# A comparison on VectorE that waits for GpSimd: incidence transposition and layer-norm shift in a two-layer graph kernel

## The chip, the cores and the metric

The kernel runs on one core of a Trainium2 chip. Five engines work side by side, each with an instruction queue of its own that runs strictly in the order in which it was written: TensorE (PE in the profile; its weight loads are shown apart as PEld), VectorE (DVE), ScalarE (ACT), GpSimd (POOL) and SyncE (SP), which here only issues DMAs. They are held together by semaphores: an instruction waits until a counter has reached a value, and adds one to another when it is done. The metric is the device time of one launch in microseconds (us).

## The reference

There are 16 samples, each with 512 nodes of 256 features (`x`) and a 512x512 adjacency `adj`, mostly zeros. Two layers follow each other, each with a residual and a layer norm:

```python
# layer 0: hypergraph convolution twice, with a layer norm between
H  = (adj != 0);  w = first row of adj
Dn = 1 / (H @ w);  Be = 1 / H.sum(axis=nodes)
conv(v, W, b) = Dn * (H @ (Be * (H.T @ (v @ W.T)))) + b
h = relu(conv(x, W1, b1));  h = layer_norm(h) * gamma + beta
x = layer_norm(x + (conv(h, W2, b2) + x))
# layer 1: attention weights from x, then three hops
e = leaky_relu(sj + si.T + ab);  T = rows of (adj * exp(e)) divided by their sums
out = relu(x @ Wk0 + T @ x @ Wk1 + T @ T @ x @ Wk2 + bk)
x = layer_norm(x + out)
```

All of it is float32. The kernel splits each operand of a large product into a rounded high part and the remaining low part (`_hi`, `_lo`) and adds the products of the parts.

## The kernel before, in words

The whole program is written out by hand, engine by engine, in one function with nested helpers. A prologue (`layer0`) loads and prepares the weights and computes layer 0 of sample 0. Then come 16 rounds, `body(r, ...)`: round r computes layer 1 of sample r, interleaved with layer 0 of sample s = r + 1 and the second half of the last hop of sample r - 1. The round's order is written once per engine, and the queues meet only at semaphores. Rows of 128 nodes are the tiles, four per sample; TensorE accumulates in eight banks of PSUM (`ps`).

At the end of a round VectorE runs `residual_sum(s)`: four sums into `resid` (L884), their statistics (L888) and six short instructions (L864 to L874, in `moments`) that end in `var_eps0`. GpSimd's `power_sum(s)` raises it to the power -1/2 (L440, `rstd0`) and multiplies it with the negative mean (L442, `shift0`). In the next round ScalarE's `normalise_X` makes the four pieces of X from `resid`, `shift0` and `rstd0` (L517), and TensorE transposes X (`transpose_X`, L1196).

Behind `residual_sum(s)` VectorE's queue holds `transpose_incidence(s + 1)` (L781): one comparison of the transposed adjacency `adjT` with zero (L786) makes `incT`, 128x2048 numbers, and two short instructions make the edge weights. Then the next round begins with `edges`: from TensorE's counts it makes `nodes_of` (L795) and its inverse `Be` (L797), and then, four times, `edge_lo` (L800) from ScalarE's `edge_hi` (L507). ScalarE writes `edge_hi` after the four pieces of X. TensorE's order at the beginning of a round is `gather1(s)`, the second half of the last hop of sample r - 1, `transpose_X(r)`, `scatter1(s)`. In round 0 there is no last hop yet. `scatter1` needs `incT`, the edge weights, `edge_hi` and `edge_lo`; nearly all matmuls are issued in the helper `product` (L1099). GpSimd's next work after `shift0` is `prepare_resid` (L414), once X is done.

The lines of GpSimd and of ScalarE in question:

```python
def power_sum(s):                                            # GpSimd
    eng.wait_ge(sum_moments, 6 * (s + 1))
    eng.tensor_tensor(rstd0[:, :], var_eps0[:, :], minus_half[:, :], ALU.pow).then_inc(rstd0_ready, 1)
    eng.wait_ge(rstd0_ready, s + 1)
    eng.tensor_tensor(shift0[:, :], neg_mean0[:, :], rstd0[:, :], ALU.mult).then_inc(shift0_ready, 1)

def normalise_X(r):                                          # ScalarE
    eng.wait_ge(shift0_ready, r + 1)
    for t in range(NT):
        eng.activation(X[:, t, :], resid[:, t, :], ACT.Identity, bias=shift0[:, t:t + 1], ...)
```

`wait(eng, semaphore, count)` issues a wait only where the count is above zero.

Of the kernel before, what the change touches and what calls it, by code (L numbers as in the profile page):

```python
# [6 lines left out]
def resnorm_hypergraph_attention_kernel(  # L7
# [55 lines left out]
    with ctx:  # L63
# [3 lines left out]
        def sem(name):  # L67
            return ctx.enter_context(nc.semaphore(name))
# [191 lines left out]
        shift0_ready = sem("shift0_ready")  # L260
# [55 lines left out]
        def wait(eng, semaphore, count):  # L316

            if not isinstance(count, int) or count > 0:
                eng.wait_ge(semaphore, count)
# [370 lines left out]
        def _(eng):  # L690
            def low(dst, src, high, done):

                eng.tensor_tensor(dst, src, high.bitcast(f32), ALU.subtract).then_inc(done, 1)  # L693
# [87 lines left out]
            def transpose_incidence(s):  # L781

                eng.wait_ge(adjT_ready, 4 * (s + 1))
                wait(eng, scatter2_psum, 2 * s)
                wait(eng, scatter1_psum, 4 * s)
                eng.tensor_scalar(incT[:, :, :], adjT[:, s % 2, :, :], 0.0, None, ALU.not_equal).then_inc(incT_ready, 1)  # L786
                w_col = adjT[:, s % 2, :, 0:1]
                eng.tensor_copy(edge_hi[:, :, D:D + 1], w_col).then_inc(w_hi_ready, 1)
                eng.wait_ge(w_hi_ready, s + 1)
                low(edge_hi[:, :, D + 1:DE], w_col, edge_hi[:, :, D:D + 1], w_ready)  # L790
# [178 lines left out]
            def layer0():  # L969
                split_input(0)  # L970
                w1_low()
                transpose_incidence(0)
                widen_beta()
                edges(0)
                scale_w2()
                degrees(0)
                centre_w2()
                turn_low(0)
                split_w2()
                hidden_low(0)  # L980
                constant_dots()
                weight_dots(0)
                hidden_norm(0)
                hidden_out(0)
                weight_dots(1)
                split_dots()
                edges2(0)
                split_input(1)
                residual_sum(0)
                transpose_incidence(1)  # L990
                eng.wait_ge(dot_steps, DOT_STEPS)

            def body(r, last_hop, first_layer, prepare):
# [54 lines left out]
                if prepare:  # L1048
                    transpose_incidence(s + 1)
# [290 lines left out]
```

## Time and profile before

| what | value |
|---|---|
| median of 3 runs | 870.34 us (869.90 to 870.75) |
| profiled execution, its own time | 869.31 us |
| span of its trace, first to last instruction | 867.5 us |
| mean granted clock of TensorE | 0.985 of full speed |
| busy: TensorE, weight loads | 831.5 us (96%), 780.1 us (90%) |
| busy: VectorE, ScalarE, GpSimd | 670.6 us (77%), 508.7 us (59%), 189.8 us (22%) |
| chain that ended last, by engine | PE 76%, ACT 12%, POOL 6%, DVE 3% |

The span is the time between the first and the last instruction in the trace; the execution's own time is 1.8 us longer. The chain that ended last is followed back from the last instruction to whatever released it, so its shares tell which engine's work was being waited for. An engine's busy share is a mean over all stages.

### The profile page before, as it was taken

The page shows a single profiled execution, that of the slowest core. Times are in us where ns is not written, and L with a number is a line of the kernel's source. Part 1 is how long each engine was busy: PE and PEld are TensorE (multiplying, and loading weights), DVE is VectorE, ACT ScalarE, POOL GpSimd, SP SyncE. Part 2 cuts the span into 40 slices and gives each one's busy share as a digit, 9 for nine tenths or more (in the row PEclk, how much of TensorE's full clock was granted, in tenths as well). Part 3 has the DMA queues.
Part 4 walks back from the last instruction along what each step waited for, and adds up shares of the span by engine and source line. Part 5 has one row for each costly group of instructions (what it writes and reads, how often), then busy time and mean ns, then how long its engine had stood idle before and what let it go on. Part 6 is the DMA issues. An engine that isn't in the chain of part 4 may idle for free.

```text
span 867.5 us, 15810 instructions
## 1 busy us (share of the span) xinstructions
PE 831.5 (96%) x6016; PEld 780.1 (90%) x6016; DVE 670.6 (77%) x1649; ACT 508.7 (59%) x1071; POOL 189.8 (22%) x156
## 2 busy tenths in 40 slices
PE   6879999999999999999999999999999999999885
PEld 6769999989899998989999898999989899998874
DVE  4865978787787878878787887878788797877654
ACT  3537457393755739375573937647393764739352
POOL 2410222221122322112232211223221122322100
PEclk9989999999999999999999999999999999999978
DMA  9052051606125150512415051151705116100001
GB/s 281 5 84 38 20 79 49 99 13 122 14 62 85 49 98 6 118 24 56 92 50 97 3 123 22 54 93 49 98 1 130 19 51 96 49 2 1 25 1 48
DMA packets 145451, 52.26 MB, mean 60 GB/s; under 512 B 118240, under 2 KB 136800, under 8 KB 145376
## 3 DMA queue, kind: packets, MB, share of 16 engines
q1 hardware_dynamic: 143520, 49.17, 28.4%
q10 hardware_dynamic: 1856, 2.10, 0.7%
q8 instruction: 47, 0.77, 0.4%
q14 instruction: 28, 0.23, 0.1%
HBM read 42.87 MB, written 8.39 MB: 59 GB/s over the span
## 4 chain that ended last, share of the span: by engine, by line
PE 76%; ACT 12%; POOL 6%; DVE 3%; issue 2%; DMA 1%; ACTq 0%; POOLq 0%; DVEq 0%
PE ps L1099 69%; POOL square_sum L431 5%; ACT square L602 3%; ACT expo L557 2%; PE ps L1196 2%; PE ps L1171 2%; ACT att_hi L568 2%; PE ps L1142 2%; ACT expo L562 1%; ACT hid_hi L589 1%; ACT hid L591 1%; DMA adj_sb<-in_adj_dram 1%; PE ps L1217 1%; ACT z L581 1%; ACT X_pair L517 0%
## 5 line engine op out<-in xcount | busy, mean ns | idle before, releaser
L517 ACT ACTIVATE X_pair<-resid,shift,rstd 128x256 f32<-128x256 f32 x64 | 33.2, 590 | 148.9 <-POOL shift L442 148.9
L440 POOL TENSOR_TENSOR rstd<-var_eps,minus_half 128x4 f32<-128x4 f32 x16 | 30.4, 1901 | 260.3 <-DVE var_eps L874 260.3
L1099 PE MATMUL ps<-edge_hi,incT 128*128 128x256 f32 (+1 forms) x512 | 86.3, 289 | 0.9 <-DVE edge_lo L800 0.7
L1099 PE MATMUL ps<-node_hi,inc 128*128 128x256 f32 (+1 forms) x512 | 83.8, 285 | 1.7 <-ACT node_hi L607 1.7
L1099 PE MATMUL ps<-edge_lo,incT 128*128 128x256 f32 x512 | 83.7, 284 | 0.0
L1099 PE MATMUL ps<-node_lo,inc 128*128 128x256 f32 x512 | 82.1, 283 | 0.0
L693 DVE TENSOR_TENSOR att_lo<-expo,att_hi 128x512 fp32r<-128x512 f32 x64 | 73.6, 1188 | 4.2 <-ACT att_hi L568 3.6
L1099 PEld LDWEIGHTS ps<-edge_hi,incT 128*128 128x128 f32 x512 | 71.2, 190 | 4.0 <-issue 0.9
L1099 PEld LDWEIGHTS ps<-node_hi,inc 128*128 128x128 f32 x512 | 70.8, 191 | 2.5 <-ACT node_hi L607 2.5
L1099 PEld LDWEIGHTS ps<-edge_lo,incT 128*128 128x128 f32 x512 | 71.1, 190 | 1.4 <-DVE edge_lo L808 0.2
L1099 PEld LDWEIGHTS ps<-node_lo,inc 128*128 128x128 f32 x512 | 70.7, 191 | 0.0
L1099 PE MATMUL ps<-wk_hi,XT_hi 128*128 128x260 f32 (+1 forms) x256 | 68.1, 348 | 0.6 <-DVE XT_lo L693 0.6
L1099 PE MATMUL ps<-wk_lo,XT_hi 128*128 128x260 f32 (+1 forms) x256 | 66.8, 343 | 0.0
L1099 PE MATMUL ps<-wk_hi,XT_lo 128*128 128x260 f32 (+1 forms) x256 | 66.5, 342 | 0.0
L543 ACT ACTIVATE mix<-ps,Dn 128x256 f32<-128x256 f32 x64 | 25.1, 476 | 67.8 <-DVE Dn L821 67.8
L913 DVE TENSOR_TENSOR expo<-expo,adjT 128x512 f32<-128x512 f32 x64 | 42.6, 690 | 28.6 <-ACT expo L562 28.6
L420 POOL TENSOR_TENSOR rstd<-var_eps,minus_half 128x4 f32<-128x4 f32 x16 | 21.6, 1351 | 194.7 <-DVE var_eps L874 194.7
L693 DVE TENSOR_TENSOR hid_lo<-hid,hid_hi 128x512 fp32r<-128x512 f32 x64 | 45.2, 710 | 23.6 <-ACT hid L591 23.6
L507 ACT ACTIVATE edge_hi<-ps,Be 128x256 fp32r<-128x256 f32 x128 | 51.3, 464 | 16.0 <-PE ps L1099 12.4
L800 DVE SCALAR_TENSOR_TENSOR edge_lo<-ps,Be,edge_hi 128x256 fp32r<-128x256 f32 x64 | 26.5, 476 | 42.7 <-ACT edge_hi L507 42.7
L431 POOL TENSOR_TENSOR square_sum<-square_sum,square 128x512 f32<-128x512 f32 x32 | 48.6, 1519 | 15.3 <-ACT square L602 13.0
L612 ACT ACTIVATE turn_hi<-z 128x256 fp32r<-128x256 f32 x64 | 25.5, 418 | 44.0 <-DVE z L933 44.0
(147 smaller groups left out, 2199.5 us busy)
## 6 DMA issues: line engine op xcount, KB each, us to landing
adj_sb<-in_adj_dram SPq DMA_DIRECT2D x16, 1024.0 KB, 5.6
adj_blocks<-in_adj_dram SPq DMA_DIRECT2D x56, 256.0 KB, 7.0
x_sb<-in_x_dram SPq DMA_DIRECT2D x16, 512.0 KB, 4.8
out_dram<-out_sb SPq DMA_DIRECT2D x16, 512.0 KB, 3.2
adjT<-in_L_gnn_W_dram ACTq DMA_DIRECT2D x2, 512.0 KB, 8.0
X_pair<-in_L_gnn_Wk_dram ACTq DMA_DIRECT2D x1, 768.0 KB, 10.8
z<-in_L_gnn_Wv_dram ACTq DMA_DIRECT2D x1, 256.0 KB, 11.4
z<-in_L_gnn_aw_dram SPq DMA_DIRECT2D x1, 256.0 KB, 6.3
```

The source lines that it names most:

```text
L420: eng.tensor_tensor(rstd1[:, :], var_eps1[:, :], minus_half[:, :], ALU.pow).then_inc(rstd1_ready, 1)
L431: eng.tensor_tensor(square_sum[:, :], square_sum[:, :], square[:, t % 2, :], ALU.add).then_inc(squares_added, 1)
L440: eng.tensor_tensor(rstd0[:, :], var_eps0[:, :], minus_half[:, :], ALU.pow).then_inc(rstd0_ready, 1)
L507: eng.activation(edge_hi[:, t, 0:D], src, ACT.Copy, scale=Be[:, t:t + 1]).then_inc(edge_hi_ready, 1)
L517: eng.activation(X[:, t, :], resid[:, t, :], ACT.Identity, bias=shift0[:, t:t + 1], scale=rstd0[:, t:t + 1]).then_inc(X_ready, 1)
L543: eng.activation(mix[:, t, :], ps[:, t, 0:D], ACT.Copy, scale=Dn[:, t:t + 1]).then_inc(mix_scaled, 1)
L602: eng.activation(square[:, t % 2, :], hid[:, t, :], ACT.Square).then_inc(squared, 1)
L612: eng.activation(turn_hi[:, t * D:(t + 1) * D], z1[:, t, :], ACT.Copy).then_inc(hop_hi_ready, 1)
L693: eng.tensor_tensor(dst, src, high.bitcast(f32), ALU.subtract).then_inc(done, 1)
L800: eng.scalar_tensor_tensor(edge_lo[:, t, :], ps[:, t, 0:D], Be[:, t:t + 1], edge_hi[:, t, 0:D].bitcast(f32), ALU.mult, ALU.subtract)\
L913: eng.tensor_tensor(expo[:, j, :], expo[:, j, :], adjT[:, r % 2, j, :], ALU.mult).then_inc(att_ready, 1)
L1099: last = eng.matmul(dst[:, 0:width], stationary, moving, start=(n == 0), stop=(n == len(terms) - 1))
```

## The change

VectorE's comparison in `transpose_incidence(s)` gets a fourth semaphore to wait for: `shift0_ready` must have reached s, which means that GpSimd has written the shift of sample s - 1, the sample whose `residual_sum` stands just ahead in VectorE's queue. No instruction is added, removed or moved on any engine; for s = 0 the helper issues no wait.

```diff
                 eng.wait_ge(adjT_ready, 4 * (s + 1))
                 wait(eng, scatter2_psum, 2 * s)
                 wait(eng, scatter1_psum, 4 * s)
+
+                wait(eng, shift0_ready, s)
                 eng.tensor_scalar(incT[:, :, :], adjT[:, s % 2, :, :], 0.0, None, ALU.not_equal).then_inc(incT_ready, 1)
```

## Rows read from the trace of the kernel before

**Rows 1.** Page, busy us (share of the span) and instructions, by engine

```profile
PE 831.5 (96%) x6016; PEld 780.1 (90%) x6016; DVE 670.6 (77%) x1649; ACT 508.7 (59%) x1071; POOL 189.8 (22%) x156
```

**Rows 2.** Waits, whole span: who waited for whom, us in total, times, longest

```profile
ACT X_pair L517 <- POOL shift L442: 148.9, 16, 9.4
...
PEld ps L1196 <- ACT X_pair L517: 9.2, 16, 3.4
...
PE ps L1196 <- ACT X_pair L517: 6.1, 2, 3.2
```

**Rows 3.** Timeline of VectorE, 465.8 to 468.9: start us, us, engine, line [idle before]

```profile
466.26 0.16 DVE L874 SCALAR_TENSOR_TENSOR var_eps<-square_dev,gap_square 128x4 f32<-128x4 f32 x1
466.37 1.23 DVE L786 TENSOR_SCALAR incT<-adjT 128x2048 fp32r<-128x2048 f32 x1
...
468.09 0.16 DVE L795 TENSOR_SCALAR nodes_of<-ps 128x4 f32<-128x4 f32 x1 [0.20 <-PE ps L1099]
468.28 0.18 DVE L797 RECIPROCAL Be<-nodes_of 128x4 f32<-128x4 f32 x1
```

**Rows 4.** Timeline of GpSimd, the same stretch

```profile
466.50 1.96 POOL L440 TENSOR_TENSOR rstd<-var_eps,minus_half 128x4 f32<-128x4 f32 x1 [16.32 <-DVE var_eps L874]
468.54 0.20 POOL L442 TENSOR_TENSOR shift<-neg_mean,rstd 128x4 f32<-128x4 f32 x1
```

**Rows 5.** Line L440 by itself: duration ns min/median/max, first and last start

```profile
L440 POOL TENSOR_TENSOR rstd<-var_eps,minus_half x16: 1007/1960/1967, 59.7 to 821.5; 128x4 f32<-128x4 f32 x16
```

**Rows 6.** Timeline of the last sample's power, 815 to 832

```profile
821.54 1.01 POOL L440 TENSOR_TENSOR rstd<-var_eps,minus_half 128x4 f32<-128x4 f32 x1 [16.33 <-DVE var_eps L874]
```

**Rows 7.** Timeline of all engines, 468.7 to 475, a round of the steady part

```profile
468.78 2.08 ACT L517 ACTIVATE X_pair<-resid,shift,rstd 128x256 f32<-128x256 f32 x4 [9.39 <-POOL shift L442]
...
470.28 0.64 PE L1099 MATMUL ps<-turn_lo,att_hi 128*128 128x256 f32 x4
470.76 1.54 ACT L507 ACTIVATE edge_hi<-ps,Be 128x256 fp32r<-128x256 f32 x4
470.91 0.86 PEld L1196 LDWEIGHTS ps<-ident,X_pair 128*128 128x128 f32 x8 [0.20 <-ACT X_pair L517]
...
471.00 2.38 POOL L414 TENSOR_TENSOR resid<-x_sb,b_row 128x1024 f32<-128x1024 f32 x1 [2.25 <-ACT X_pair L517]
471.25 1.66 DVE L800 SCALAR_TENSOR_TENSOR edge_lo<-ps,Be,edge_hi 128x256 fp32r<-128x256 f32 x4 [2.79 <-ACT edge_hi L507]
...
471.88 0.86 PE L1099 MATMUL ps<-edge_hi,incT 128*128 128x258 f32 x4
...
472.58 0.77 PE L1099 MATMUL ps<-edge_lo,incT 128*128 128x256 f32 x4
...
473.18 0.65 PE L1099 MATMUL ps<-edge_hi,incT 128*128 128x258 f32 x4
...
474.14 0.64 PE L1099 MATMUL ps<-edge_hi,incT 128*128 128x258 f32 x4
```

**Rows 8.** Timeline, slices of 0.05 us at 472.2, 472.35, 472.65 and 472.95

```profile
471.83 0.47 ACT L507 ACTIVATE edge_hi<-ps,Be 128x256 fp32r<-128x256 f32 x1
...
472.35 0.39 PE L1099 MATMUL ps<-edge_hi,incT 128*128 128x258 f32 x1
...
472.44 0.47 DVE L800 SCALAR_TENSOR_TENSOR edge_lo<-ps,Be,edge_hi 128x256 fp32r<-128x256 f32 x1
...
472.96 0.38 PE L1099 MATMUL ps<-edge_lo,incT 128*128 128x256 f32 x1
```

**Rows 9.** Timeline of round 0, 56 to 70

```profile
59.74 1.97 POOL L440 TENSOR_TENSOR rstd<-var_eps,minus_half 128x4 f32<-128x4 f32 x1 [15.09 <-DVE var_eps L874]
...
62.08 2.07 ACT L517 ACTIVATE X_pair<-resid,shift,rstd 128x256 f32<-128x256 f32 x4 [8.15 <-POOL shift L442]
...
64.21 1.97 PE L1196 MATMUL ps<-ident,X_pair 128*128 128x128 f32 x8 [3.24 <-ACT X_pair L517]
```

**Rows 10.** Busy by stretch, round 0: us, PE PEld DVE ACT POOL, granted clock, DMA

```profile
64.20:67.20 3.00, 2.99 (x14) 2.99 (x15) 2.61 (x6) 2.48 (x6) 2.37 (x1) 0.50 1.62 128
67.20:68.20 1.00, 1.00 (x10) 1.00 (x9) 0.34 (x1) 0.00 (x0) 0.00 (x0) 0.92 1.13 99
```

## The prediction

> **What bounds the kernel now.** I began with the busy shares: TensorE stands at 96% [rows 1], so only time in which TensorE itself stands still, or in which its matmuls come later than their usual spacing, can be won or lost. The second view was the list of waits [rows 2]. The longest wait that belongs to the changed place is ScalarE's: 148.9 us over 16 rounds, up to 9.4 us each, until GpSimd has written shift0. ScalarE's waiting costs nothing in itself; what counts is who waits for ScalarE's result. The same list says it: TensorE's weight loads at L1196 (transpose_X) wait for X 16 times, 9.2 us in all, the longest 3.4 us. So the chain is VectorE's variance, GpSimd's power and product, ScalarE's four pieces of X, TensorE's transposes, and its last link is late in every round.
>
> The third view was the order of time in one round of the steady part, first VectorE [rows 3], then GpSimd [rows 4]. VectorE starts the comparison (incT) at 466.37 us, 0.13 us before GpSimd starts the power at 466.50. The power of 128x4 numbers then takes 1.96 us. The grouped row of that line shows 1007 ns as its shortest and 1960 as its median [rows 5], and the short one is that of the last sample, in whose round no incT is made [rows 6]: 1.01 us, with the same 16.3 us of idle GpSimd before it. With a median of 1960 and a mean of (15 x 1.96 + 1.01)/16 = 1.90 us, 15 of the 16 are slow, and 15 is the number of samples behind whose variance VectorE starts an incT. I read from this that the comparison keeps GpSimd from its operands: 1.96 - 1.01 = 0.95 us per sample.
>
> **The change, part by part.** It adds one wait, moves no instruction on any engine, and adds nothing to any other queue. For sample 0 the count is 0 and no wait is issued; 15 remain, of which one stands in the prologue and 14 in rounds 0 to 13. They act on the X of samples 0 (prologue) and 1 to 14. The X of sample 15 is untouched.
>
> *GpSimd and ScalarE.* The power starts at 466.50 as before and lasts 1.01 instead of 1.96 us, ending at 467.51. The product follows 0.08 us after it and takes 0.20 [rows 4], so shift0 stands at 467.79 instead of 468.74. ScalarE started X 0.04 us after that (468.78) [rows 7], now at 467.83: 0.95 us earlier. Its next group, edge_hi, came 1.98 us after the start of X (470.76); it can come at 469.81.
>
> *VectorE, which now waits.* incT cannot start at 466.37 any more. I take for VectorE the 0.04 us hand-over that ScalarE shows: 467.83, that is 1.46 us later. Queued behind it are the two small instructions that write the edge weights, nodes_of and Be of the next sample, then the edge_lo group. From the start of incT to the end of Be it took 468.46 - 466.37 = 2.09 us, 0.20 of them a wait for TensorE that is over by then [rows 3], so 1.89: Be stands at 469.72. ScalarE needs Be at 469.81, so the later Be is hidden behind X by 0.09 us. If this cover fails by a little, edge_hi comes later by as much, and the spare below takes it. incT itself ends at 469.06 and TensorE wants it at about 471.7. VectorE stood idle for 2.79 us before edge_lo [rows 7], and this idle time pays for the wait.
>
> A rule of the Trainium skill bears on the 0.95 us. By SBUF — State Buffer, section "Who interferes with whom", a tensor_scalar in a 2-port mode takes the read and write pair that VectorE and GpSimd share, whoever issues first has it for the whole instruction, and the other fully blocks. By that rule alone the power would start when incT ends (467.60) and end 1.01 later, at 468.61; the row says 468.46, so the block was 0.15 us shorter than the rule makes it. By the rule X would gain 1.10 us, and the sum below would be 0.15 us larger in the first round and the same elsewhere.
>
> *TensorE, first gain: the transposes.* In [rows 7] groups of four matmuls follow each other at 0.48 us (473.18 to 474.14 is eight matmuls in 0.96 us, 0.12 each). The group before the transposes starts at 470.28, so the transposes could start at 470.76. They start at 470.91, because X is late: 0.15 us lost. The profile calls it 0.20 us of idle weight load. I take 0.15; the ends are 0 (the change of operand kind costs it anyway) and 0.20. With X ready at 469.91 the wait is gone with 0.85 us to spare.
>
> *TensorE, second gain: scatter1.* The eight matmuls of its first product start at 471.88, and the next product at 473.18: 1.30 us, where eight take 0.96. The lost 0.34 us sit at two places [rows 8]: the fourth matmul, at 472.35, follows the fourth edge_hi (471.83 + 0.47 = 472.30), and the eighth, at 472.96, follows the fourth edge_lo (472.44 + 0.47 = 472.91). Both come from ScalarE's lateness behind X. With edge_hi from 469.81 its fourth part ends at 469.81 + 1.54 = 471.35, and edge_lo, which starts 0.49 us after edge_hi and takes 1.66, ends at 471.96. TensorE, with scatter1 from about 471.73, wants them at 472.09 and 472.57. They are early by 0.7 and 0.6 us, so the whole 0.34 goes. Ends: 0 and 0.34.
>
> So a round gains 0.15 + 0.34 = 0.49 us, and 14 rounds 6.9 us.
>
> *Round 0.* No last hop of an older sample lies between the first product and the transposes, so TensorE sits idle for 3.24 us until X comes [rows 9], and the 0.95 us are gained whole. The power there is the slow one too (1.97 us). The clock is the open point: behind that idle stretch the granted clock is 0.50, the 1.2 GHz level of the two (1.2 and 2.4), for 3.0 us [rows 10]. With 2.3 us idle instead I expect the fall all the same. Ends: 0 and 0.95 + 1.5 us if the clock stays up (3.0 us at half speed cost 1.5).
>
> *Sum.* 6.9 + 0.95 = 7.8 us against the profiled execution's 869.31 us (span 867.5 and 1.8 around it): 861.5. The median of the three runs is 870.34, 1.03 above that execution, so against the median I forecast 862.5 us, -0.9%. What is late next is GpSimd's sum of squares before L1171, whose chain starts at TensorE's own hidden product and so moves with it.
>
> **The rivals.**
> *Only the transposes gain.* If scatter1's slow first product belongs to the change from transposes to matmuls and not to late operands, 14 x 0.20 + 0.95 = 3.7 us are gained: 866.6. Against it: the two gaps sit exactly where the fourth edge_hi and edge_lo end.
> *Nothing but round 0.* The 0.15 us are a seam between two kinds of matmul as well: 0.95 us, 869.4, which cannot be told from no change (within 0.2%, 1.7 us, is what a measurement here can tell).
> *The clock holds in round 0.* 7.8 + 1.5 = 9.3 us: 861.0. For it: the idle stretch is a third shorter. Against it: the granted clock was at 0.50 as soon as the transposes began. The Trainium skill, TensorE: Matmul & The Clock Gate, section on the clock gate, has the clock halved after idling and given back after sustained work; the rows agree on both levels, and no row shows the shorter stretch at this place.
> *Slower: the late comparison takes the path.* If the power is slow for a reason of its own and stays at 1.96 us, incT starts at 468.78 and Be ends at 468.78 + 1.89 = 470.67. Up to 470.76 ScalarE would not notice; from there every 0.1 us of further delay in the hand-over to VectorE costs 15 x 0.1 = 1.5 us. With a hand-over of 0.3 us instead of 0.04, Be ends at 470.93, 0.17 late, and 15 x 0.17 = 2.6 us make 872.9. Against it: the last sample's power was fast after the same idle time, and the hand-over to ScalarE was 0.04.
> *The wait does nothing:* if shift0 were there before VectorE arrives. It is not: VectorE arrives at 466.37, shift0 at 467.79 at the earliest.
>
> **How the numbers follow.** Forecast 0.68; only the transposes 0.12; clock holds 0.08; nothing but round 0 0.07; slower 0.05. The low end takes the largest terms without the whole of the clock: 14 x 0.54 + 0.95 + 1.5 = 10.0, 860.3. The high end is the rival with the transposes alone and a little for the spread of the runs (869.90 to 870.75): 867.0. Outside lie the 0.12 of the last two cases and some of the tails. Faster by over 0.2%: 0.68 + 0.12 + 0.08 = 0.88; within: 0.07; slower: 0.05.
>
> **What would show it.** GpSimd's rstd at L440 at a median of 1.01 us instead of 1.96; incT starting just after the shift; ScalarE's X 0.95 us earlier against the variance; no wait of L1196 for X in rounds 1 to 14, and about 2.3 us in round 0; scatter1's first product at 0.96 us; each of rounds 1 to 14 shorter by 0.5 us. It is wrong if the power stays slow, if VectorE starts incT much later than 0.1 us behind the shift, if Be comes after 470.7, or if the first product of scatter1 keeps its 1.30 us.

## The result, and the profile after

The changed kernel takes 858.73 us (median of 4 runs, 858.15 to 860.49) against 870.12 us (4 runs, 868.57 to 870.75): a ratio of 0.9876, 95% interval 0.9861 to 0.9891. Run twice more beside the kernel before it gave 0.9891 (0.9877 to 0.9904) and 0.9883 (0.9870 to 0.9896). The direction was right and the mechanism was there, but the gain was larger than forecast (11.4 us by the first medians, 9.1 and 9.9 by the later ones, 7.8 forecast), and 858.73 lies below the low end of the range, 860.3.

In the changed kernel lines from 786 on are two higher: incT is L788, the transposes L1198, `product` L1101. Its trace has 15825 instructions instead of 15810: the waits themselves stand there as fifteen semaphore instructions on VectorE, and nothing else was added. First GpSimd's power alone, with the shortest, median and longest duration in ns, which answers to [rows 5]:

```profile
L440 POOL TENSOR_TENSOR rstd<-var_eps,minus_half x16: 1006/1007/1011, 60.2 to 813.0; 128x4 f32<-128x4 f32 x16
```

All 16 now take 1.01 us. Then the order of time on VectorE and on GpSimd in a round of the steady part (start us, us, engine, line), which answers to [rows 3, 4]:

```profile
512.05 0.16 DVE L876 SCALAR_TENSOR_TENSOR var_eps<-square_dev,gap_square 128x4 f32<-128x4 f32 x1
513.71 1.23 DVE L788 TENSOR_SCALAR incT<-adjT 128x2048 fp32r<-128x2048 f32 x1 [1.50 <-POOL shift L442]
514.85 0.17 DVE L790 CAST edge_hi<-adjT 128x4 fp32r<-128x4 f32 x1
...
515.33 0.18 DVE L799 RECIPROCAL Be<-nodes_of 128x4 f32<-128x4 f32 x1
```

```profile
512.29 1.01 POOL L440 TENSOR_TENSOR rstd<-var_eps,minus_half 128x4 f32<-128x4 f32 x1 [16.32 <-DVE var_eps L876]
513.38 0.20 POOL L442 TENSOR_TENSOR shift<-neg_mean,rstd 128x4 f32<-128x4 f32 x1
```

VectorE now idles for 1.50 us and starts incT 0.13 us behind the end of the shift, not 0.04 as I had taken from ScalarE. Be ends at 515.51. All engines in the same round, which answers to [rows 7]:

```profile
513.61 2.08 ACT L517 ACTIVATE X_pair<-resid,shift,rstd 128x256 f32<-128x256 f32 x4 [8.43 <-POOL shift L442]
...
515.60 1.54 ACT L507 ACTIVATE edge_hi<-ps,Be 128x256 fp32r<-128x256 f32 x4
515.83 2.39 POOL L414 TENSOR_TENSOR resid<-x_sb,b_row 128x1024 f32<-128x1024 f32 x1 [2.26 <-ACT X_pair L517]
...
516.07 0.65 PE L1101 MATMUL ps<-turn_lo,att_hi 128*128 128x256 f32 x4
516.08 1.66 DVE L802 SCALAR_TENSOR_TENSOR edge_lo<-ps,Be,edge_hi 128x256 fp32r<-128x256 f32 x4 [0.58 <-ACT edge_hi L507]
516.45 0.90 PEld L1198 LDWEIGHTS ps<-ident,X_pair 128*128 128x128 f32 x8
516.55 1.04 PE L1198 MATMUL ps<-ident,X_pair 128*128 128x128 f32 x8
...
517.34 0.73 PE L1101 MATMUL ps<-edge_hi,incT 128*128 128x258 f32 x4
...
517.91 0.63 PE L1101 MATMUL ps<-edge_lo,incT 128*128 128x256 f32 x4
...
518.38 0.64 PE L1101 MATMUL ps<-edge_hi,incT 128*128 128x258 f32 x4
```

Be comes 0.09 us before ScalarE wants it, as worked out. Read TensorE's rows by their distances, before and after: last group to transposes 0.63 and 0.48 (470.28 to 470.91; 516.07 to 516.55); transposes to scatter1 0.97 and 0.79; scatter1's first product 1.30 and 1.04. Together 2.90 and 2.31: 0.59 us gained per round. The whole span confirms it. These are pieces of the chain that ended last (start us, us, what), of the kernel before and then of the changed one, at the transposes of rounds 1 and 14:

```profile
115.97 1.08 PE ps L1196 x8
...
775.26 1.09 PE ps L1196 x8
```

```profile
115.79 0.87 PE ps L1198 x8
...
767.21 0.87 PE ps L1198 x8
```

Thirteen rounds take 659.29 us before and 651.42 after: 50.71 and 50.11 us, 0.61 less per round. Up to the end of round 1's transposes only 0.39 us are won (117.05 and 116.66), although round 0 is where X counts whole. The reason lies ahead of the change: in this run the power of sample 0 started 0.5 us later (at 60.2 instead of 59.74 [rows 9]). From that power to the transposes of round 1 it is 56.21 us in the kernel before and 55.40 in the changed one, and in the traces of the repeated runs below 56.31 against 55.22 and 55.32. That is the 0.95 us forecast for round 0, within 0.2. The changed kernel's round 0 (transposes with the idle time ahead, then the stretches with the granted clock in the third column from the right, to be held against [rows 9, 10]):

```profile
63.73 1.15 PE L1198 MATMUL ps<-ident,X_pair 128*128 128x128 f32 x8 [2.29 <-ACT X_pair L517]
```

```profile
63.70:65.00 1.30, 1.26 (x9) 1.18 (x10) 0.93 (x3) 1.30 (x4) 1.18 (x1) 0.86 1.62 132
65.00:68.20 3.20, 3.20 (x17) 3.20 (x17) 1.93 (x4) 1.10 (x3) 1.19 (x1) 0.52 1.30 125
```

The idle time fell from 3.24 to 2.29 us, 0.95 as forecast. The clock still falls to the 1.2 GHz level for some 3 us, only later, in scatter1 instead of at the transposes.

### The profile page after: what moved, and what is told of

Same layout as the page of the kernel before. It is cut to its first block, busy times and chain, and to the rows that moved or that the text cites. A ratio compares the mean times of both kernels' runs of the same rounds, so it can differ in the third digit from the quotient of the medians.

```text
span 858.6 us, 15825 instructions
## 1 busy us (share of the span) xinstructions
PE 823.5 (96%) x6016; PEld 778.0 (91%) x6016; DVE 669.9 (78%) x1649; ACT 510.3 (59%) x1071; POOL 175.2 (20%) x156
## 4 chain that ended last, share of the span: by engine, by line
PE 84%; ACT 7%; DVE 3%; POOL 3%; issue 1%; DMA 1%; ACTq 0%; POOLq 0%; DVEq 0%
PE ps L1101 77%; POOL square_sum L431 3%; PE ps L1173 2%; PE ps L1198 2%; PE ps L1144 2%; ACT square L602 1%; ACT expo L557 1%; ACT att_hi L568 1%; DMA adj_sb<-in_adj_dram 1%; PE ps L1219 1%; ACT expo L562 1%; ACT hid_hi L589 1%; ACT hid L591 1%; ACT X_pair L517 0%; PE ps L1114 0%
## 5 line engine op out<-in xcount | busy, mean ns | idle before, releaser
L1101 PE MATMUL ps<-node_hi,inc 128*128 128x256 f32 (+1 forms) x512 | 84.1, 286 | 1.7 <-ACT node_hi L607 1.7
L1101 PE MATMUL ps<-edge_hi,incT 128*128 128x256 f32 (+1 forms) x512 | 84.6, 287 | 1.0 <-DVE edge_lo L802 0.7
L1101 PE MATMUL ps<-node_lo,inc 128*128 128x256 f32 x512 | 82.2, 283 | 0.0
L1101 PE MATMUL ps<-edge_lo,incT 128*128 128x256 f32 x512 | 82.0, 282 | 0.0
L1101 PEld LDWEIGHTS ps<-node_hi,inc 128*128 128x128 f32 x512 | 71.1, 192 | 2.5 <-ACT node_hi L607 2.5
L1101 PEld LDWEIGHTS ps<-edge_hi,incT 128*128 128x128 f32 x512 | 70.6, 191 | 1.8 <-issue 0.9
L1101 PEld LDWEIGHTS ps<-node_lo,inc 128*128 128x128 f32 x512 | 70.8, 191 | 0.2
L1101 PEld LDWEIGHTS ps<-edge_lo,incT 128*128 128x128 f32 x512 | 70.4, 191 | 0.4 <-DVE edge_lo L810 0.2
L440 POOL TENSOR_TENSOR rstd<-var_eps,minus_half 128x4 f32<-128x4 f32 x16 | 16.1, 1007 | 260.7 <-DVE var_eps L876 260.7
L1101 PE MATMUL ps<-wk_hi,XT_hi 128*128 128x260 f32 (+1 forms) x256 | 67.9, 347 | 0.6 <-DVE XT_lo L693 0.6
L1101 PE MATMUL ps<-wk_lo,XT_hi 128*128 128x260 f32 (+1 forms) x256 | 66.9, 343 | 0.0
L1101 PE MATMUL ps<-wk_hi,XT_lo 128*128 128x260 f32 (+1 forms) x256 | 66.3, 341 | 0.0
L915 DVE TENSOR_TENSOR expo<-expo,adjT 128x512 f32<-128x512 f32 x64 | 42.6, 689 | 28.3 <-ACT expo L562 28.3
L420 POOL TENSOR_TENSOR rstd<-var_eps,minus_half 128x4 f32<-128x4 f32 x16 | 21.6, 1349 | 199.0 <-DVE var_eps L876 199.0
L1101 PEld LDWEIGHTS ps<-wk_lo,XT_hi 128*128 128x128 f32 x256 | 44.3, 191 | 5.8
```

Source lines behind the costliest of these rows:

```text
L420: eng.tensor_tensor(rstd1[:, :], var_eps1[:, :], minus_half[:, :], ALU.pow).then_inc(rstd1_ready, 1)
L915: eng.tensor_tensor(expo[:, j, :], expo[:, j, :], adjT[:, r % 2, j, :], ALU.mult).then_inc(att_ready, 1)
L1101: last = eng.matmul(dst[:, 0:width], stationary, moving, start=(n == 0), stop=(n == len(terms) - 1))
```

## The experiments

**The two kernels again: how much of the median is the change.** The same programs as before and after, run three times in all beside each other.

> The kernel before, once more, for the time and the granted clock of each run. Theory A (the rounds gain 0.6 us each, 8.4 us in 14 rounds, and what the medians show beyond some 9 us is the clock's half-speed spells, which differ from run to run in either kernel): among these runs some show a mean granted clock of 0.987 to 0.989 and lie 1.5 to 2.5 us below those at 0.985, so 867.5 to 870.8 us. Theory B (the change itself takes spells away): all runs stay at 0.985 and within 869 to 871 us.

> The changed kernel, once more. Theory A: runs at a granted clock of 0.985 near 860.5 us, at 0.989 near 858.2; against runs of the kernel before at the same clock the gain is 9.0 to 9.5 us. Theory B: most runs at 0.989, and the gain is 11 to 12 us.

> The changed kernel beside the two above, for the comparison on the same chip: 858 to 861 us, a ratio of 0.987 to 0.990 to the kernel before; runs at a granted clock of 0.985 near 860.3.

`before_again` gave 869.12 us, ratio 1.0001 (0.9992 to 1.0010); `after_again` 859.83 us and `after_third` 859.12 us, ratios as above. Within one program the runs follow the mean granted clock. Of the 11 runs of `before_again` four, at 0.987, lie between 868.31 and 868.48, and seven, at 0.985 or 0.986, between 869.01 and 870.53. The changed kernel ran at 0.985 in four of the eight runs of its first two sets (859.76 to 860.82), at 0.987 in one (859.07) and at 0.989 in three (858.07 to 858.38). At equal clock of 0.985 the middle of each is some 9.5 us apart. So Theory A holds for most of it. Of these two kernels only the changed one came up at 0.989, which leaves room for a small part of Theory B. In the traces of the kernel before (0.985) and of `before_again` (0.987) rounds 1 to 14 take 50.71 and 50.72 us each, and the difference lies behind the transposes of the last round: 42.55 us at a granted clock of 0.78, and 41.17 at 0.80. What decides it in a given run was not found.

**How much later may the comparison come?** The changed kernel with another semaphore to wait for (s counted as in the change):

```diff
-                wait(eng, shift0_ready, s)
+                wait(eng, X_ready, 4 * s - 3)     # x_piece1; x_piece2: 4 * s - 2
```

> VectorE's comparison waits until ScalarE has written the first of the four pieces of X (some 0.6 us later than for the shift). GpSimd's power still runs alone. By the spare that the prediction worked out, edge_lo's fourth piece then ends 0.2 us after TensorE wants it: of the 0.6 us per round 0.2 are lost, some 3 us over 14 rounds, 861.5 us. Rival (what the kernel gains is X alone, the edges have nothing to do with it): 858.7, as with the shift.

> The comparison waits for the second piece of X (1.1 us later than for the shift), so X is early as in the changed kernel while edge_hi starts at about the same distance from the variance as in the kernel before, or 0.1 us later. If the end of scatter1's first product is set by edge_lo, nothing of the 0.6 us per round is left: 869 to 871 us. Rival (the transposes gain 0.33 us per round whatever the edges do): 14 x 0.33 + 0.5 = 5 us below the kernel before, 865.

`x_piece1`: 863.06 us, ratio 0.9927 (0.9914 to 0.9939), with rounds of 50.37 us, 0.26 longer than in the changed kernel. That is 3.2 us above `after_again`, which ran beside it, where the theory said some 3. X is as early there, and yet:

```profile
465.86 1.57 ACT L507 ACTIVATE edge_hi<-ps,Be 128x256 fp32r<-128x256 f32 x4 [0.48 <-DVE Be L799]
...
466.24 1.04 PE L1198 MATMUL ps<-ident,X_pair 128*128 128x128 f32 x8
...
467.03 0.84 PE L1101 MATMUL ps<-edge_hi,incT 128*128 128x258 f32 x4
...
468.31 0.64 PE L1101 MATMUL ps<-edge_hi,incT 128*128 128x258 f32 x4
```

The transposes keep their 0.79 us, but scatter1's first product is back at 1.28. X alone is thus not the whole gain; the edges count.

`x_piece2`: 924.78 us, ratio 1.0640 (1.0626 to 1.0655). Both theories were wrong, by 54 us or more. Its rows:

```profile
443.04 2.08 ACT L517 ACTIVATE X_pair<-resid,shift,rstd 128x256 f32<-128x256 f32 x4 [8.43 <-POOL shift L442]
444.26 1.23 DVE L788 TENSOR_SCALAR incT<-adjT 128x2048 fp32r<-128x2048 f32 x1 [2.62 <-ACT X_pair L517]
445.26 2.46 POOL L414 TENSOR_TENSOR resid<-x_sb,b_row 128x1024 f32<-128x1024 f32 x1 [2.25 <-ACT X_pair L517]
445.41 2.33 DVE L790 CAST edge_hi<-adjT 128x4 fp32r<-128x4 f32 x1
...
448.05 0.18 DVE L799 RECIPROCAL Be<-nodes_of 128x4 f32<-128x4 f32 x1
...
449.40 0.88 PE L1101 MATMUL ps<-edge_hi,incT 128*128 128x258 f32 x4 [2.39 <-DVE edge_lo L802]
```

GpSimd's next addition starts at 445.26, and the cast of 128x4 numbers that VectorE issues 0.15 us later takes 2.33 us instead of 0.17. It ends with the addition. Here GpSimd came first and VectorE is the one that waits: the same contention, the other way round, behind the wait that I had added. Be, edge_hi and edge_lo come later by that much, and TensorE, done with the transposes, stands still for 2.39 us: its scatter1 starts 3.42 us behind the transposes instead of 0.79.

This is not yet the whole loss. Rounds take 54.54 us, 4.43 more than in the changed kernel, and 2.63 of them are scatter1's later start. Most of the rest is the clock (stretches of the same round, the granted clock third from the right):

```profile
446.00:450.60 4.60, 2.21 (x18) 1.85 (x17) 3.99 (x9) 2.34 (x6) 1.71 (x1) 1.00 0.48 70
450.60:454.30 3.70, 3.70 (x20) 3.70 (x20) 3.70 (x7) 0.20 (x1) 0.00 (x0) 0.54 0.00 0
```

Behind the standstill the clock falls to the 1.2 GHz level for most of those 3.70 us, and so once in each of rounds 1 to 14; in the changed kernel it stays up from 68.1 to 815.6 us. Four groups of scatter1 take 3.38 us here (450.71 to 454.09) and 1.88 in the changed kernel (518.38 to 520.26). The mean granted clock of the run is 0.958.

In the changed kernel the cast (514.85) is 0.98 us ahead of the addition (515.83), and in `x_piece1` it was still 0.34 ahead (465.18 to 465.52). The Trainium skill, SBUF — State Buffer, section "Who interferes with whom", says that issue order decides who blocks, whatever the shape; this run agrees, with 2.33 us for four numbers per partition.

**Is it the contention, or the delay?** The kernel before with no new wait, and another form of the comparison that runs beside the power at once: one that also writes out a sum (`one_port`), and one that reads a second tensor (`two_inputs`). `inc_count` and `zeros` are new tensors of one number per partition; what stands behind the closing brackets is left out.

```diff
-    eng.tensor_scalar(incT[:, :, :], adjT[:, s % 2, :, :], 0.0, None, ALU.not_equal)...
+    eng.tensor_scalar(incT[:, :, :], adjT[:, s % 2, :, :], 0.0, 0.0, ALU.not_equal, ALU.add,
+                      accum_out=inc_count[:, :])...                                   # one_port
+    eng.tensor_tensor(incT[:, :, :], adjT[:, s % 2, :, :],
+                      zeros[:, :].unsqueeze(2).to_broadcast([P, NT, C]), ALU.not_equal)...   # two_inputs
```

> No new wait: the kernel before, whose comparison also writes out a sum per partition that nobody reads, so that it takes a slower form (some 2.2 instead of 1.23 us, to be read from its row). It starts at once, beside the power. Theory (what delays the power is the comparison's double-speed form, which needs the path that VectorE and GpSimd share): the power takes 1.01 us though the comparison runs beside it, X comes 0.95 us earlier as in the changed kernel, incT ends at about the same distance, 858 to 860 us. Rival (any VectorE instruction beside it delays the power): the power stays at 1.96 us or grows with the comparison to 2.9, 870 us or more.

> No new wait: the comparison reads a second tensor of zeros from SBUF in place of the constant, some 2.2 us in all. Theory (a second tensor read takes the shared path too): the power waits for nearly all of it and takes some 2.9 us, X comes 1 us later than before and TensorE waits 1.1 us per round more, some 15 us: 885 us. Rival (only the double-speed form blocks): the power takes 1.01 us, and the time is that of the changed kernel, 859 us.

`one_port` 861.04 us, ratio 0.9910 (0.9896 to 0.9923); `two_inputs` 885.47 us, ratio 1.0191 (1.0175 to 1.0207). The comparison and the power in `one_port`, then in `two_inputs`:

```profile
464.16 2.29 DVE L787 TENSOR_SCALAR_CACHE_REDUCE incT<-adjT 128x2048 fp32r<-128x2048 f32 x1
...
464.28 1.01 POOL L441 TENSOR_TENSOR rstd<-var_eps,minus_half 128x4 f32<-128x4 f32 x1 [16.32 <-DVE var_eps L876]
```

```profile
475.56 2.29 DVE L788 TENSOR_TENSOR incT<-adjT,zeros 128x2048 fp32r<-128x2048 f32 x1
475.70 3.02 POOL L441 TENSOR_TENSOR rstd<-var_eps,minus_half 128x4 f32<-128x4 f32 x1 [16.32 <-DVE var_eps L877]
...
481.17 1.09 PE L1199 MATMUL ps<-ident,X_pair 128*128 128x128 f32 x8 [1.10 <-ACT X_pair L518]
```

Two comparisons of the same length, 2.29 us, started 0.12 and 0.14 us ahead of the power: beside the one the power takes 1.01 us, beside the other 3.02, which is 1.01 and nearly the rest of the comparison. So it is neither the power nor the mere presence of a VectorE instruction, but what the instruction reads and in which form. Its price reaches TensorE nearly one to one: the power of `two_inputs` takes 1.06 us more than before, and its rounds of 51.74 us are 1.03 longer. `one_port` has the gain without any wait, with rounds of 50.02 us. (Both kernels have one more small tensor at the place where, by the last experiment below, such a tensor shortens a round by some 0.1 us.) `one_port` lost some 3 us in the prologue:

```profile
16.08 2.36 POOL L415 TENSOR_TENSOR resid<-x_sb,b_row 128x1024 f32<-128x1024 f32 x1
...
16.44 2.03 DVE L790 CAST edge_hi<-adjT 128x4 fp32r<-128x4 f32 x1
```

Behind the longer comparison of sample 0 the cast comes 0.36 us after a GpSimd addition and takes 2.03 us instead of 0.36: the mechanism of `x_piece2`. TensorE waits 2.73 us for the edges there instead of 0.71 and then runs at a granted clock of 0.53 from 20 to 27 us.

**What the larger gain consists of.** The changed kernel with a wait ahead of the transposes:

```diff
                 eng.wait_ge(X_ready, 4 * (r + 1))
+                if not isinstance(r, int) or r < B - 1:
+                    eng.wait_ge(edge_hi_ready, 8 * (r + 1) + 3)
```

> The changed kernel, with a wait added on TensorE: in rounds 0 to 14 the transposes of X also wait for the third of the four edge_hi pieces, which ends about 0.28 us after the moment at which they start in the changed kernel. It tells apart what the 0.18 us are that transposes and the step to scatter1 took longer in the kernel before than now. Theory (0.06 us are the loss of the weight load that runs ahead, behind any wait; 0.12 us were scatter1's own wait for the first edge_lo piece, which is early here): a round is longer by 0.28 + 0.06 = 0.34 us, 50.44 us, and the time 864.5 us. Rival (all 0.18 us are the price of a wait ahead of the transposes): 0.46 us per round, 50.56 us, 866.3 us.

867.01 us, ratio 0.9973 (0.9962 to 0.9984), rounds of 50.51 us: 0.40 longer than in the changed kernel, between the two theories. Its rows tell why:

```profile
469.48 0.64 PE L1101 MATMUL ps<-turn_lo,att_hi 128*128 128x256 f32 x4
470.30 0.86 PEld L1200 LDWEIGHTS ps<-ident,X_pair 128*128 128x128 f32 x8 [0.38 <-issue]
470.33 1.07 PE L1200 MATMUL ps<-ident,X_pair 128*128 128x128 f32 x8 [0.21 <-ACT edge_hi L507]
...
471.15 0.73 PE L1101 MATMUL ps<-edge_hi,incT 128*128 128x258 f32 x4
...
472.19 0.63 PE L1101 MATMUL ps<-edge_hi,incT 128*128 128x258 f32 x4
```

The transposes start 0.85 us behind the group ahead of them instead of 0.48: a delay of 0.37, not of 0.28 as I had set it. Behind this wait the step to scatter1 takes 0.82 us, only 0.03 more than without one, and the first product 1.04 as in the changed kernel. So a wait ahead of the transposes is not the price of the whole 0.18 us. Where they lie, the single matmuls tell. The first two transposes start 0.165 us apart in the kernel before and 0.109 in the changed one, where the first weight load is 0.10 us ahead of its matmul (516.45 to 516.55) and not level with it (470.91): 0.06 us, double what the wait cost here. The other 0.12 lie between the last transpose and scatter1's first matmul (single instructions, the kernel before and then the changed one):

```profile
471.73 0.27 PE L1196 MATMUL ps<-ident,X_pair 128*128 128x128 f32 x1
471.88 0.36 PE L1099 MATMUL ps<-edge_hi,incT 128*128 128x258 f32 x1
```

```profile
517.31 0.27 PE L1198 MATMUL ps<-ident,X_pair 128*128 128x128 f32 x1
517.34 0.37 PE L1101 MATMUL ps<-edge_hi,incT 128*128 128x258 f32 x1
```

They follow each other at 0.15 and 0.03 us. In the kernel before, the first edge_lo piece and scatter1's first weight load:

```profile
471.25 0.48 DVE L800 SCALAR_TENSOR_TENSOR edge_lo<-ps,Be,edge_hi 128x256 fp32r<-128x256 f32 x1 [2.79 <-ACT edge_hi L507]
...
471.85 0.19 PEld L1099 LDWEIGHTS ps<-edge_hi,incT 128*128 128x128 f32 x1
```

It ends at 471.73, and the load follows 0.12 us later. `scatter1` waits for the first edge_lo piece before its first matmul, a line that stands in the listing and that I passed over. In `x_piece2`, whose row names this wait, the load likewise follows the piece by 0.12 us (449.25 to 449.37). No run moved edge_lo alone, so that it held scatter1 back before rests on these rows.

**Is TensorE's wait for the column sums free time?** The changed kernel with `sum_squares` called inside `first_hop`, behind its first product.

> The changed kernel with TensorE's column sums of the squares moved behind the first product of the first hop. In the changed kernel they wait 0.5 us per round for GpSimd's sum. If that wait is a loss of TensorE time with nothing behind it: 14 x 0.5 = 7 us less, 851.5 us. Rival (the hidden norm, the next on VectorE, then comes late and the second gather waits): 858 us or more.

874.30 us, ratio 1.0054 (1.0042 to 1.0067): the rival holds, by more than it said. The first hop, now first, stands for 1.31 us. The row names no releaser; by the kernel's order it waits for the second of four sums on VectorE (L925), which frees its bank and ends at 449.75. The hidden norm comes late:

```profile
449.01 1.40 DVE L925 TENSOR_TENSOR z<-ps,bk_row 128x256 f32<-128x256 f32 x4
...
449.85 0.73 PE L1101 MATMUL ps<-z_hi,att_hi 128*128 128x258 f32 x4 [1.31 <-issue]
...
452.36 0.16 DVE L843 TENSOR_SCALAR hid_mean<-ps 128x4 f32<-128x4 f32 x1 [1.94 <-PE ps L1173]
```

The sums had been filling a time in which TensorE could not have gone on.

**A version that is faster than both, and why.** The slow form of the comparison for all samples but the first; the same with its unused tensor at another place; and the changed kernel with that tensor.

```diff
         square_sum = sb("square_sum", [P, C])
+        inc_count = sb("inc_count", [P, 1])    # one_port_rounds and after_moved
...
         rstd1 = sb("rstd1", [P, NT])
+        inc_count = sb("inc_count", [P, 1])    # one_port_unmoved
```

> The kernel before without any new wait; the comparison takes the slow form (with the sum per partition that nobody reads) in all samples but the first, where the prologue was seen to lose some 3 us by it. Theory: the rounds of 50.02 us of the run with the slow form everywhere, and the prologue of the changed kernel: 14 x 0.08 = 1.1 us less than the changed kernel, 858.0 to 858.8 us by medians of several runs, against 859.0 to 859.8 for the changed kernel beside it. Rival (the 0.08 us per round belonged to that run): the same time as the changed kernel.

> The changed kernel with the unused tensor of one number per partition set aside at the same place as in the kernel with the slow comparison, so that all tensors behind it lie at other addresses; nothing else differs. The rounds with the slow comparison were 0.08 to 0.10 us shorter, spread over all matmuls from the first hop on (24.2 to 24.36 against 24.33 to 24.44 us from the column sums to the transposes). If that is the addresses: rounds of 50.02 us here, 1.2 us less than the changed kernel, 857.8 to 858.5 us. Rival (it is the comparison itself, or VectorE's earlier start): rounds of 50.10 us, 859 to 860 us.

> The slow comparison in all samples but the first, no new wait, with the unused tensor set aside behind all others, so that the tensors before it lie where they lie in the changed kernel. Addresses: rounds of 50.10 us, as in the changed kernel, 858 to 859.5 us. Rival (the comparison): rounds of 50.00 us and 856.0 to 857.0 us.

| | tensors moved | not moved |
|---|---|---|
| wait for the shift | after_moved 857.61 us, 0.9862 (0.9845 to 0.9878), rounds 50.03 us | after_third 859.12 us, 0.9883 (0.9870 to 0.9896), rounds 50.15 us |
| slow comparison, no wait | one_port_rounds 856.43 us, 0.9851 (0.9838 to 0.9864), rounds 49.99 us | one_port_unmoved 859.52 us, 0.9888 (0.9873 to 0.9903), rounds 50.10 us |

The rounds follow the column, not the row: the 0.07 to 0.15 us per round belong to the addresses of the tensors behind the added one, and the slow comparison without a wait is worth as much as the fast one with it. The intervals of the first row overlap and those of the second are 0.0009 apart, so the addresses rest on the rounds in the traces more than on the medians. The runs of a row come from two chips and those of a diagonal from one; on either chip the moved kernel has the shorter rounds. The pattern repeats within the round: from the transposes to the last group of `wk_hi` with `XT_hi` ahead of the column sums the median round takes 24.24 us in both moved kernels and 24.32 in both others. The expectation of `one_port_rounds` had put the difference down to the comparison, and the time came out 1.6 us below its range.

## Why the prediction was wrong

*GpSimd and ScalarE: right.* The power went from 1.96 to 1.01 us, the shift and X came 0.95 us earlier. That the comparison's form is the cause is shown by `one_port` and `two_inputs`. In `two_inputs` the power took 2.01 us more for a comparison that had 2.15 us left, and before [rows 3, 4] 0.95 more for one that had 1.10 left: both times the added time is 0.15 us less than what was left, where the rule of the Trainium skill that the prediction quotes would make it the whole. So it is with the cast in `x_piece2`, where GpSimd came first: 2.16 more for an addition that had 2.31 left. Whether the block ends early, or the first 0.15 us of the blocked instruction need no operand, no run tells apart.

*VectorE's wait: right in size, wrong in its margins.* The hand-over was 0.13 instead of 0.04 us, and Be still came ahead of ScalarE's need. But I had the nearest danger wrong. I counted 0.6 us of spare until the edges are late, after which losses would grow by the tenth; `x_piece1`, at 0.26 us per round, fits that. 0.98 us behind the place where the cast now stands there is a cliff, GpSimd's next addition (L414), whose row stood in [rows 7]: 2.2 us for the cast, and 4.4 us for the round with TensorE's standstill and the clock that falls behind it. I had looked for contention only where it was being removed.

*TensorE, the failing step: "the eight matmuls of its first product start at 471.88".* I took that start as given by the transposes, 0.97 us behind theirs, and asked only what was late behind it. It was itself late, by the first edge_lo. The terms as measured: transposes 0.15 (forecast 0.15); the weight load that does not run ahead behind the wait 0.06 (not counted); scatter1's start 0.12 (not counted); its first product 0.26 (forecast 0.34). The 0.08 us missing from the last are no lateness: scatter1's first two matmuls start 0.20 us apart in both kernels, so that much belongs to the change from transposes to matmuls, as the first rival had it for the whole. The sum is 0.59 from one round's rows and 0.61 over thirteen rounds, against 0.49. Fourteen such rounds make 8.5 us instead of 6.9. The upper end of the step, 0.54 us, was built from the same two places and so could not hold it.

*Round 0: the idle time right, the clock as expected.* The clock fell anyway; nothing of the 1.5 us of that rival came.

*The range.* Against the profiled execution the changed one gains 8.8 us (869.31 to 860.49). That is about 0.95 + 8.5 less the 0.5 us by which its prologue was longer. The step above alone would not have left the range: with 8.5 for 6.9 the forecast is 860.9. That 858.73 lies below 860.3 is in part chance. Three of the changed kernel's first four runs came out at a granted clock of 0.987 to 0.989 and below 859.1 us, and the first four of the kernel before, with a median of 870.12, lay 1.0 to 1.5 us above the medians of its later sets (868.59 to 869.12). Runs of one program spread by over 2 us, and I gave the low end nothing for it.

*The rivals.* "Only the transposes" and "nothing but round 0" are out by the rows, but for the 0.08 us named above. The slower case did not come up, but its kind did in `x_piece2`, by another mechanism than the one I had priced.

## What to carry to other kernels

A tiny GpSimd instruction whose duration is twice that of its like is worth a look at what VectorE runs beside it: the form and the operands of that instruction decide, and a wait or another form of the same operation removes it. When a wait is added, look also for the next GpSimd instruction behind the released place, since whoever starts second pays, even for four numbers, and TensorE's standstill behind it can cost clock as well. And when a late operand costs time at two places of a product, check whether the product's own start is a third.

## What the runs showed of the hardware that was not expected

- A VectorE cast of 128x4 numbers took 2.33 us instead of 0.17 when it was issued 0.15 us behind a GpSimd addition of 2.46 us.
- A standstill of TensorE of 2.39 us was followed by 3.70 us at a granted clock of 0.54, and so in each of fourteen rounds (`x_piece2`).
- GpSimd's other power of 128x4 numbers (L420) takes 1.40 us instead of 1.01 in 14 of 16 cases, before and after the change. In a round of the changed kernel (329.34 us) a VectorE product of two tensors (L915) began 0.16 us ahead of it. What this costs was not tried.
- A comparison of 2.29 us that writes out a sum leaves GpSimd's power at 1.01 us; one of the same 2.29 us with two tensors from SBUF makes it 3.02.
- One more tensor of a single number per partition, set aside ahead of others, shortened rounds of 50.10 to 50.15 us to 49.99 to 50.03. In the traces compared, the difference is spread in hundredths over TensorE's matmuls. Which of the moved tensors it is was not tried.
- The hand-over from GpSimd to VectorE took 0.13 us where that to ScalarE took 0.03 for the same instruction's end.
